# A graph attention layer and a mixture of experts on one core: a third low half on GpSimd, K2 cleared in slices, x brought in during attention, maxima spread between score tiles

## The edit

A third group's low half (group 5) goes from DVE to GpSimd, which does its output work after it. GpSimd clears K2 in 13 slices, one after each projected chunk, in place of one clearing of all of it. The x of the residual is loaded into `spare`, the second mask buffer, in the first three steps of the last chunk of attention, and `mix` uses it there. A group's first block of the maxima stays ahead of its scores and the second comes after the first score tile. The copies of the identity come after the first four mask activations, the copy of the triangular table comes ahead of the gate, and the weights' part of the map (`map_facts(1)`) is made between the first layers of the first two blocks.

```diff
 assert 2 * MAXBLOCKS == 14
-POOL_GROUPS = (1, 3)
+POOL_GROUPS = (1, 3, 5)
...
             g.tensor_tensor(wv[:, LO], wv32, wv[:, HI], ALU.subtract).then_inc(w_lo, 1)
-            g.memset(K2[:, :, :], 0.0).then_inc(consts, 1)
-            g.wait_ge(consts, 1)
-            g.memset(K2[DK:DK + 1, :, :], 1.0).then_inc(consts, 1)
-            g.wait_ge(consts, 2)
-            g.memset(V[:, :, :, DK:DK + 1], 1.0).then_inc(consts, 1)
-            g.wait_ge(consts, 3)
+            for c in range(CHUNKS):
+                g.wait_ge(v_free, c * 2 + 4)
+                at = slice(c * C, (c + 1) * C)
+                if c:
+                    g.wait_ge(consts, c * 3)
+                g.memset(K2[:, :, at], 0.0).then_inc(consts, 1)
+                g.wait_ge(consts, c * 3 + 1)
+                g.memset(K2[DK:DK + 1, :, at], 1.0).then_inc(consts, 1)
+                g.wait_ge(consts, c * 3 + 2)
+                g.memset(V[:, c * 2:c * 2 + 2, :, DK:DK + 1], 1.0).then_inc(consts, 1)
+            g.wait_ge(consts, 3 * CHUNKS)
...
                     load_weights(s + 1)
+                    if last and s % H < len(X_LOADS):
+                        first, end = X_LOADS[s % H]
+                        sp.dma_start(spare[:, 2 * first * D:2 * end * D].rearrange("p (t d) -> p t d", d=D),
+                                     x.rearrange("(t p) d -> p t d", p=P)[:, 2 * first:2 * end, :]).then_inc(x_in, 16)
...
+            sp.wait_ge(x_in, 16 * len(X_LOADS))
...
         def _(a):
-            a.wait_ge(eye_in, 16)
-            a.activation(ident[:, :], prob[:, 0, 0:P], ACT.Copy)
-            a.activation(identb[:, :], prob[:, 0, 0:P], ACT.Copy).then_inc(const_a, 1)
...
                     a.activation(masks[0][:, turned, at], spare[:, at], ACT.Identity, bias=lift[:, 0:1],
                                  scale=MASKED).then_inc(piece_done, 2)
+                if not turned:
+                    a.wait_ge(eye_in, 16)
+                    a.activation(ident[:, :], prob[:, 0, 0:P], ACT.Copy)
+                    a.activation(identb[:, :], prob[:, 0, 0:P], ACT.Copy).then_inc(const_a, 1)
...
-                        def max_blocks():
-                            for b in blocks if other else ():
+                        def max_blocks(some):
+                            for b in some if other else ():
                                 if b == 0 and ahead + u == 2:
                                     beyond = nxt != parity
                                     pe.wait_ge(q_in, 32 * (PAIRS * (c + 1) + 1) if beyond else 32 * (PAIRS * c + pair + 2))
                                 max_block(other[0], other[2], other[3], b)
 
-                        if g != 6:
-                            max_blocks()
+                        at_once = blocks[:0] if g == 6 else blocks[:1]
+                        max_blocks(at_once)
                         scored = the_step(u + (g + 1) // NG)
                         for i in range(GROUPS[(g + 1) % NG]) if scored else ():
                             score(scored[0], scored[1], scored[2], scored[3], (g + 1) % NG, i)
-                            if g == 6 and i == 1:
-                                max_blocks()
+                            if i == (1 if g == 6 else 0):
+                                max_blocks(blocks[len(at_once):])
+                        if not scored:
+                            max_blocks(blocks[len(at_once):])
                         for i in range(GROUPS[g - 1]):
                             weigh(s, u, h, g - 1, i)
...
-        x1 = sb("x1", [P, TILES, D], F32)
+        assert TILES * D == 2 * N
+        x1 = spare[:, :].rearrange("p (t d) -> p t d", t=TILES)
...
         def _(v):
-            for (first, end), loaded in zip(X_LOADS, x_in):
-                v.wait_ge(loaded, 16)
-                for t in range(2 * first, 2 * end):
-                    v.wait_ge(proj_done, t + 1)
-                    v.tensor_tensor(x1[:, t, :], proj[:, t % 2, 0:D], x1[:, t, :], ALU.add).then_inc(x1_done, 1)
-                    v.wait_ge(x1_done, t + 1)
-                    v.bn_stats(stats[:, t, :], x1[:, t, :]).then_inc(norm["stats"], 1)
-                    if t == EARLY_TILES.stop - 1:
-                        normal.variance(v, 0, EARLY_TILES)
-                        normal.reciprocal_deviation(v, 0, EARLY_TILES)
-                        v.sem_inc(norm["xl"], 2)
-                    c, part = divmod(t - EARLY_TILES.stop, 2)
-                    if 0 <= c < ROWS:
-                        (normal.centre, normal.low)[part](v, c, c % 2)
+            for t in range(TILES):
+                v.wait_ge(proj_done, t + 1)
+                v.tensor_tensor(x1[:, t, :], proj[:, t % 2, 0:D], x1[:, t, :], ALU.add).then_inc(x1_done, 1)
+                v.wait_ge(x1_done, t + 1)
+                v.bn_stats(stats[:, t, :], x1[:, t, :]).then_inc(norm["stats"], 1)
+                if t == EARLY_TILES.stop - 1:
+                    normal.variance(v, 0, EARLY_TILES)
+                    normal.reciprocal_deviation(v, 0, EARLY_TILES)
+                    v.sem_inc(norm["xl"], 2)
+                c, part = divmod(t - EARLY_TILES.stop, 2)
+                if 0 <= c < ROWS:
+                    (normal.centre, normal.low)[part](v, c, c % 2)
             normal.variance(v, 1, LATE_TILES)
             normal.reciprocal_deviation(v, 1, LATE_TILES)
...
             a.dma_start(smallw[:, :, :], w_dram[:, :, E * EXPERT:E * EXPERT + SMALL]).then_inc(small_in, 16)
-            for (first, end), loaded in zip(X_LOADS, x_in):
-                tiles = slice(2 * first, 2 * end)
-                a.dma_start(x1[:, tiles, :], x.rearrange("(t p) d -> p t d", p=P)[:, tiles, :]).then_inc(loaded, 16)
...
             a.wait_ge(const_in, 80)
+            a.wait_ge(tables_in, 16)
+            a.activation(upper[:, :], table("upper"), ACT.Copy).then_inc(tables_half, 1)
 
...
 
-            a.wait_ge(tables_in, 16)
-            a.activation(upper[:, :], table("upper"), ACT.Copy).then_inc(tables_half, 1)
             a.wait_ge(experts_done, 1)
...
             experts = load_experts(pe, 0, 2)
-            for n in range(2):
-                first(n, n, experts[n])
+            first(0, 0, experts[0])
             map_facts(1)
+            first(1, 1, experts[1])
...
 
-    with (nc.sbuf_tensor("K", [P, H, N], F16) as K, nc.sbuf_tensor("K2", [P, 2, N], F16) as K2,
-          nc.sbuf_tensor("V", [P, TILES, H, VW], F16) as V, nc.sbuf_tensor("spare", [P, 2 * N], F32) as spare):
-        project(nc, x, adj, w_qk, w_v, eye, q_dram, K, K2, V, spare)
-        attend(nc, adj, adj_t, eye, q_dram, K, K2, V, spare, att_dram, w_all, w_dram)
     xn_dram = nc.dram_tensor("xn_dram", [N + P, 2 * D], F16, kind="Internal").ap()
     y_dram = nc.dram_tensor("y_dram", [TOP * N + BLOCKS * P, D], F32, kind="Internal").ap()
-    mix(nc, x, att_dram, xn_dram, y_dram, table_values, gb1, gb2, w_dram, be1, be2, before, out)
+
+    with nc.sbuf_tensor("spare", [P, 2 * N], F32) as spare:
+        with (nc.sbuf_tensor("K", [P, H, N], F16) as K, nc.sbuf_tensor("K2", [P, 2, N], F16) as K2,
+              nc.sbuf_tensor("V", [P, TILES, H, VW], F16) as V):
+            project(nc, x, adj, w_qk, w_v, eye, q_dram, K, K2, V, spare)
+            attend(nc, x, adj, adj_t, eye, q_dram, K, K2, V, spare, att_dram, w_all, w_dram)
+        mix(nc, spare, att_dram, xn_dram, y_dram, table_values, gb1, gb2, w_dram, be1, be2, before, out)
```

More of the change, by code:

```diff
@@ L389, in _, with attend @@
             project_chunk(CHUNKS - 1, 0)
-def attend(nc, adj, adj_t, eye, q_dram, K, K2, V, spare, att_dram, w_all, w_dram):
+def attend(nc, x, adj, adj_t, eye, q_dram, K, K2, V, spare, att_dram, w_all, w_dram):
     with ExitStack() as ctx:
@@ L435, in attend @@
         diag_done = sem("diag_done")
+        x_in = sem("x_in")
         w_in, w_halves, w_stored = sem("w_in"), sem("w_halves"), sem("w_stored")
@@ L840, in _, with mix @@
             written_out(pair_of_steps)
-def mix(nc, x, att_dram, xn_dram, y_dram, table_values, gb1, gb2, w_dram, be1, be2, before, out):
+def mix(nc, spare, att_dram, xn_dram, y_dram, table_values, gb1, gb2, w_dram, be1, be2, before, out):
     with ExitStack() as ctx:
@@ L948, in mix @@
         small_in, const_in = sem("small_in"), sem("const_in")
-        x_in = [sem(f"x_in{i}") for i in range(len(X_LOADS))]
         att_in = [sem(f"att_in{i}") for i in range(TURNED)]
```

## What the kernel has to compute

```python
# x: 3327 x 256 float32, adj: 3327 x 3327 of 0 and 1 with the diagonal set
# 8 heads of 64; 8 experts of hidden size 512, the best 2 are used per node
n = layernorm(x)
keys, queries, values = (einsum('nj,hjk->hnk', n, W) for W in (Wks, Wqs, Wvs))
atts = einsum('hqk,hmk->hqm', queries, keys) / 64 ** 0.5
atts = softmax(atts - 1e16 * (1 - max(adj, eye)), axis=-1)
x = x + einsum('hqm,hmk,hko->qo', atts, values, Wo)
n = layernorm(x)
gate = softmax(relu(n @ gw1 + gb1) @ gw2 + gb2)
top_w, top_idx = top_k(gate, 2);  top_w = softmax(top_w)
combine = zeros(3327, 8) with top_w added at top_idx
x = x + sum over e of combine[:, e] * (gelu(n @ we1[e] + be1[e]) @ we2[e] + be2[e])
```

## Baseline

| what | value |
|---|---|
| time of 3 runs | 2295.83 us median (2294.4 to 2296.14) |
| the profiled execution | 2294.99 us, its span 2293.2 us, granted TensorE clock 0.961 on average |
| TensorE matmuls, all | 2089.8 us busy (91%) |
| DVE / ScalarE / GpSimd, all | 1914.5 us (83%) / 1737.1 us (76%) / 884.4 us (39%) |
| L548, low half on GpSimd, 128x768 | 208 times, 1655 ns each |
| L610, low half on DVE | 624 times, 1083 ns each |
| L597, maximum over a block, on DVE | 784 + 672 times, 672 ns each, and 142 ns for reading each maximum |
| L697 and L699, exponents on ScalarE | 832 times each, 874 and 878 ns |
| from 1000 to 1500 us (30 steps of attention) | TensorE 496.45 us busy, DVE 467.17, ScalarE 450.04, GpSimd 206.50, clock 1.00 |
| x read again in the mix | 3.4 MB |

### Profiler output for the unedited kernel

How to read it: one execution, slowest core, us unless ns; L and a number is a source line. 1 busy time by engine, 2 the same in 40 slices (tenths; PEclk the granted TensorE clock), 3 DMA queues, 4 the chain that set the end, 5 groups by cost and what they waited for, 6 DMA issues and landing times. The chain is left out here.

```text
span 2293.2 us, 60132 instructions
## 1 busy us (share of the span) xinstructions
PE 2089.8 (91%) x23681; PEld 1713.0 (75%) x23682; DVE 1914.5 (83%) x4445; ACT 1737.1 (76%) x2520; POOL 884.4 (39%) x994
## 2 busy tenths in 40 slices
PE   3969999999999999999999999999999996618993
PEld 2647888888888888888888888888888884517882
DVE  6658999999999999999999999999999983674445
ACT  2458989898898989899898989989898882304441
POOL 3003443434343443434344343434344341107771
PEclk9989999999999999999999999999999997759997
DMA  5883333333334333333333333333333217836666
GB/s 141 181 212 93 92 108 92 101 100 103 98 91 109 88 102 98 104 97 100 101 87 105 96 106 95 101 100 93 103 91 108 46 39 173 173 149 127 150 149 217
DMA packets 266467, 259.21 MB, mean 113 GB/s; under 512 B 162464, under 2 KB 226336, under 8 KB 265440
## 3 DMA queue, kind: packets, MB, share of 16 engines
q1 hardware_dynamic: 250016, 217.23, 37.6%
q0 software_dynamic: 7568, 21.24, 3.2%
q10 hardware_dynamic: 8624, 17.17, 2.1%
HBM read 143.35 MB, written 38.54 MB: 79 GB/s over the span
## 5 line engine op out<-in xcount | busy, mean ns | idle before, releaser
L697 ACT ACTIVATE prob<-scores 128x768 f32<-128x768 f32 (+1 forms) x832 | 726.9, 874 | 40.0 <-PE scores L769 24.3
L767 PE MATMUL scores<-Q,K 128*128 128x256 f16 x2704 | 738.2, 273 | 0.2 <-ACT prob_hl L699 0.2
L768 PE MATMUL scores<-Q,K 128*128 128x256 f16 x2704 | 738.1, 273 | 0.0
L548 POOL TENSOR_TENSOR prob_hl<-prob,prob_hl 128x768 f16<-128x768 f32 x208 | 344.2, 1655 | 1017.6 <-ACT prob_hl L699 1017.6
L699 ACT ACTIVATE prob_hl<-scores 128x768 f16<-128x768 f32 (+1 forms) x832 | 730.6, 878 | 0.0
L610 DVE TENSOR_TENSOR prob_hl<-prob,prob_hl 128x768 f16<-128x768 f32 (+1 forms) x624 | 675.7, 1083 | 57.8 <-ACT prob_hl L699 56.4
L783 PE MATMUL outp<-V,prob_hl 128*128 128x129 f16 x5408 | 585.4, 221 | 2.8 <-DVE prob_hl L610 2.1
L785 PE MATMUL outp<-V,prob_hl 128*128 128x65 f16 x5408 | 563.5, 193 | 0.0
L597 DVE CUSTOM_DVE_ANT_0 ring<-ring,mask 128x512 f32<-128x512 f32 (+1 forms) x784 | 498.5, 672 | 38.3 <-PE ring L746 29.2
L783 PEld LDWEIGHTS outp<-V,prob_hl 128*128 128x128 f16 x5408 | 490.0, 97 | 25.4 <-DVE prob_hl L610 3.0
L746 PE MATMUL ring<-K,Q 128*128 128x512 f16 (+1 forms) x1456 | 482.7, 370 | 26.0 <-DVE blockmax L597 7.5
(11 more groups left out here) (170 smaller groups left out, 2092.5 us busy)
## 6 DMA issues: line engine op xcount, KB each, us to landing
K<-K SPq DMA_DIRECT2D x104, 416.0 KB, 4.0
stage<-in_adj SPq DMA_DIRECT2D x97, 416.0 KB, 3.3
stage<-in_adj_t SPq DMA_DIRECT2D x97, 416.0 KB, 4.3
w<-in_w_all SPq DMA_DIRECT2D x105, 85.0 KB, 3.0
w_dram<-w SPq DMA_DIRECT2D x104, 85.0 KB, 2.6
w<-w_dram ACTq DMA_DIRECT2D x4, 2048.0 KB, 14.0
q_dram<-qk SPq DMA_DIRECT2D x52, 128.0 KB, 2.4
K<-qk SPq DMA_DIRECT2D x52, 128.0 KB, 2.5
```

The costliest lines, as they stand in the source:

```text
L548: g.tensor_tensor(prob_hl[:, i, LO, 0:cols], prob[:, i, 0:cols], prob_hl[:, i, HI, 0:cols], ALU.subtract).then_inc(pool_lo_done, 1)
L697: a.activation(prob[:, g % 2, 0:cols], scores[:, g % 2, 0:cols], ACT.Exp)
L767: pe.matmul(o, K[:, h, t * P:(t + 1) * P], Q[:, parity, h, :], start=True, stop=False)
L768: pe.matmul(o, K2[:, u, t * P:(t + 1) * P], Q2[:, u, :], start=False, stop=False)
```

## Measured

The edit cost 4.3% of the run time.

The changed kernel takes 2394.91 us (median of 4 runs, 2394.3 to 2395.61) against 2295.98 us: ratio 1.0432, 95% interval 1.0414 to 1.045. It is 99 us slower.

What follows compares the result with a forecast made beforehand. TensorE was taken to set attention's pace, with DVE costing time only at undrained ring banks. Sum: 2296 - 25 (steps) - 3 (masks) - 7 (x) - 1 (triangle) = 2260; predicted 2262 us, range 2242 to 2284.

Steps and rivals of the forecast that it cites:

- The third low half taken off DVE frees 1.08 us of its 15.6 per step.: In attention's steps: moving that work to GpSimd frees DVE time; with spread maxima, 25 of about 40 us gained.
- GpSimd's low half would come in time for TensorE: In attention's steps: it takes 1.65 us on GpSimd, 0.57 longer, while TensorE still has about 1.7 us of work.
- The strongest way to the other side: GpSimd's half late each attention step, 0.57 us on TensorE's path, 59 us over 104 steps: 2344 us; slower: 0.06.
- Ring waits, 25 us to be gained in the steps.: In attention: ring-bank waits cost TensorE 0.11 us each, 37 us, plus 7.5 us; 25 of about 40 us gained.
- First masks ahead of the identity, 3 us.: At attention's start: first masks no longer wait 4.9 us for the identity, TensorE starts its maxima later; 3 us gained.
- Clearing K2 in slices changes nothing.: GpSimd's clearing of K2 in slices was claimed to change nothing at either end.
- x out of the mix, 7 us: In the mix: projection waited 19.4 us for attention's rows while x shared the DMA engines; without x, 7 us back.
- the triangle, 1 us.: Ahead of the gate: copying the triangular table earlier was claimed to gain 1 us.

## Looking back

### Why the prediction was wrong

The prediction was 2262 us with 2242 to 2284, faster with a chance of 0.9; measured are 2394.91 us. The measured outcome has one main cause: **DVE's negation of the row maximum, 2 elements per partition, was held until GpSimd's third low half ended, in 103 of 104 steps.** It took 1.55 us (median) where it had taken 0.17, TensorE waited 125.1 us for it at the row turn, where two small matmuls turn the negated maxima into the row that is added to the scores, and with the negation alone taken out the changed kernel ran in 2255.16 us, 139.8 us less. The same edit in the kernel before measured no gain (2294.72 us against 2296.54).

- *"The third low half taken off DVE frees 1.08 us of its 15.6 per step."* This is the step that failed, together with a wait of nothing at the row turn, which the prediction counted only as TensorE's own work. It treated DVE and GpSimd as if only the amount of work counted. The low half, the second float16 part of a group's exponents, went from DVE's queue onto GpSimd at the very moment when DVE's next instructions are the reduction of the block maxima and the negation, and the negation could not run beside it. DVE gave up 1.08 us of work a step and took on 1.4 us of standing: from 1000 to 1500 us it is busy 444.99 us in about 28.1 steps, 15.8 us a step (28.1 is TensorE's 5560 instructions over the 198 of a step). The Trainium skill, "SBUF — State Buffer", section "Who interferes with whom", has such a rule: DVE in a two-port mode, which `tensor_scalar` can enter, and GpSimd contend for a shared pair of ports, whoever issues first holds it for the whole instruction, and `tensor_reduce` never contends on trn2. The runs agree. With the third low half alone moved on the kernel before, the negation took 0.17 us where it started 0.04 us ahead of GpSimd's instruction and 1.65 us where it started with it. With GpSimd's 1.65 us instruction cut into pieces of 0.67 us it took 0.58. The reduction took 0.17 us in the 12 steps of the changed kernel, and in the 12 of the kernel without the negation, in which it started inside GpSimd's instruction.
- *GpSimd's low half would come in time for TensorE.* Right. From 100 to 1900 us the weight loads waited 9.0 us in 50 waits for GpSimd, and this isn't hidden by the wait at the row turn: without the negation it was 9.8 us in 54. The strongest way to the other side, a late low half for 2344 us, named the wrong mechanism: the wait was for another instruction, and it cost more than that low half's whole 0.57 us of extra time.
- *Ring waits, 25 us to be gained in the steps.* The size was met in the kernel without the negation, but not by the mechanism, and in part by luck. The prediction priced each wait for a ring bank (the PSUM buffers of the maxima) at 0.11 us, and added 37 and 7.5 us to "about 40" where it is 44.5. With the low half back on DVE and only the maxima spread, that wait fell from 112.4 us to 18.4 us, and the stretch from the first score to the last weighing gained 3.4 us, not 37: the weight loads waited for low halves instead, 59.4 us where it had been 1.6. With the third low half on GpSimd as well and the negation taken out the stretch is 1712.0 us against 1734.6, 22.6 us less, with the ring wait at 19.8 us. So 19 of the 22.6 us came with the third low half and the negation's removal together, and emptying the wait for the ring was worth little by itself.
- *First masks ahead of the identity, 3 us.* Mis-sized: from attention's first memory clear to the first score it took 21.5 us after (146.3 to 167.8) and 22.5 before (152.5 to 175.0), 1 us. DVE starts its maxima when TensorE has the identity, and that now follows 6.39 us of masks.
- *Clearing K2 in slices changes nothing.* Wrong, 6 us were gained, and by the same mechanism as the main loss, turned round. In the kernel before, the two large clearings on GpSimd held two small `tensor_scalar` instructions of DVE on 10 columns, and two more instructions queued behind the first of them (DVE, then GpSimd, 8 to 45 us):

```profile
15.83 0.16 DVE L120 TENSOR_TENSOR work<-stats 128x10 f32<-128x10 f32 x1
16.03 5.37 DVE L122 TENSOR_SCALAR moments<-work 128x10 f32<-128x10 f32 x1
16.11 5.29 DVE L123 TENSOR_TENSOR work<-work 128x10 f32<-128x10 f32 x1
...
21.48 5.61 DVE L126 TENSOR_SCALAR work<-work 128x10 f32<-128x10 f32 x1
```

```profile
15.73 5.63 POOL L296 MEMSET K<- 128x6656 f16 x1
21.43 5.64 POOL L298 MEMSET K<- 1x6656 f16 x1
```

  After the change (DVE, same instructions) they take their 0.17 us:

```profile
16.38 0.17 DVE L122 TENSOR_SCALAR moments<-work 128x10 f32<-128x10 f32 x1
...
16.74 0.17 DVE L126 TENSOR_SCALAR work<-work 128x10 f32<-128x10 f32 x1
```

  The first projection matmul starts at 24.2 us in place of 34.4, and the last q and k projection matmul at 139.8 in place of 145.9. The slices were not tried by themselves, but nothing else in the change touches this stage, and the kernel before with only the third low half moved kept 34.5 and 146.3. The rows were there in the profile of before, and they held the warning for the rest of the change.
- *x out of the mix, 7 us; the triangle, 1 us.* From the last weighing to the end 11.2 us were gained. The 7 us came: from the last weighing to the last product of the mix's projection it is 53.3 us against 60.8. The projection's matmuls take 38.1 us after (2035.5 to 2073.6) and 46.4 before (1924.0 to 1970.4). But the long first wait, which the prediction meant to shorten, is still there; the waits in the middle are gone. The waits from 1990 to 2075 us in the changed kernel:

```profile
PE proj L1331 <- DMA w<-att_dram: 15.0, 1, 15.0
```

  One wait of 15.0 us, where there were three of 19.4 us in all, the longest 14.2. So the loading of x was not what the long wait stood for. The 1 us was too small: from the last product of the gate's first layer to the experts' first second-layer product it is 3.9 us less (68.3 against 72.2). The counts no longer wait for the copy of the triangle, and the map of the weights, to which the prediction gave no term, is made before the second block's first layer. The two were not parted.

The third low half on GpSimd cost 76 us on the kernel before, where the negation was held in 52 steps, and 120 us (2394.91 against 2274.77) on the kernel with all the rest of the change, where it was held in 103. What of that rest moves the negation behind GpSimd's start stays open; the spread maxima are the likely part, but they were not tried by themselves.

### What to carry to other kernels

Before work is moved between DVE and GpSimd, list what DVE does during the GpSimd instruction, down to the smallest `tensor_scalar`: here 2 elements cost 140 us because the instruction stood until GpSimd's ended, and TensorE stood behind it. Such standing shows as a long mean duration of a tiny instruction, not as a wait of its engine, so compare each small group's mean and its minimum. Three ways out are shown: let the reduction write the negated maxima's column itself, which is not held beside GpSimd and is done earlier (2255 us), cut GpSimd's instruction into pieces (2296 us), or leave the work where it was (2275 us). And a wait that an edit empties is not yet time gained: see what the engine waits for next.

### What the runs showed of the hardware

- The negation, a `tensor_scalar` of 128x2 from float32 to float16, ends within 0.03 us of the GpSimd instruction that was under way when it started (103 of 103 steps of the changed kernel, a low half of 1.65 us). A `tensor_scalar` of 128x10 stood in the same way behind one that only writes SBUF (the clearing, 5.6 us). A `tensor_tensor` of 128x10 with both inputs in SBUF took 0.16 us beside the clearing, but stood 1.64 us behind a GpSimd subtraction, which reads SBUF (kernel before, 13 to 16.5 us, GpSimd and then DVE):

```profile
13.68 2.11 POOL L295 TENSOR_TENSOR wv<-K,wv 128x1024 f16<-128x1024 f32 x1
```

```profile
14.18 1.64 DVE L118 TENSOR_TENSOR work<-stats 128x10 f32<-128x10 f32 x1
```

  The Trainium skill, "SBUF — State Buffer", section "Who interferes with whom", says that a DVE instruction with two SBUF inputs contends with a GpSimd instruction that reads SBUF and not with one that only writes it; the trace agrees.
- It holds in the other direction too. GpSimd's L561, 128x128, takes 398 ns in the changed kernel (there L572) and 1112 ns (median) in the kernel before, where in 90 of 104 steps it starts beside one of DVE's low halves and each time ends 0.25 to 0.26 us after it. In the kernel before, from 1000 to 1018 us, GpSimd and then DVE:

```profile
1004.87 1.11 POOL L561 TENSOR_TENSOR out_sb<-out_sb,inv 128x128 f32<-128x128 f32 x1
```

```profile
1004.70 1.02 DVE L610 TENSOR_TENSOR prob_hl<-prob,prob_hl 128x768 f16<-128x768 f32 x1
```

- A clearing on GpSimd takes as long for one partition as for 128: 5.64 us for 1x6656 and 5.63 us for 128x6656 float16, and from start to start 5.69 and 5.70 us.
